# Two more half tiles of weights made during the first product, graph rows ahead of the experts, four places for gathered rows

**Profiler page.** How to read it: one execution, slowest core, us unless ns; L and a number is a source line. 1 busy time by engine, 2 the same in 40 slices (tenths; PEclk the granted TensorE clock), 3 DMA queues, 4 the chain that set the end, 5 groups by cost and what they waited for, 6 DMA issues and landing times. The chain is left out here.

```text
span 872.0 us, 10529 instructions
## 1 busy us (share of the span) xinstructions
PE 730.4 (84%) x2824; PEld 442.2 (51%) x2824; DVE 522.6 (60%) x1070; ACT 514.2 (59%) x525; POOL 393.0 (45%) x333
## 2 busy tenths in 40 slices
PE   6999999999977883999869977579989887989760
PEld 2444445544457772885434433245433377878650
DVE  5465545483735511668598998898977466113242
ACT  0075763275944450448799999967699643545330
POOL 2500002167811577465688510010588216776664
PEclk9999999999979995999979989889999998989885
DMA  9999999757983574787748856546971134778672
GB/s 351 402 422 425 426 424 422 318 170 244 344 292 109 152 228 129 212 232 237 266 156 280 300 185 206 188 145 197 308 263 36 37 113 144 234 223 249 187 232 62
DMA packets 87897, 208.07 MB, mean 239 GB/s; under 512 B 13216, under 2 KB 63936, under 8 KB 71584
## 3 DMA queue, kind: packets, MB, share of 16 engines
q1 hardware_dynamic: 61632, 159.36, 52.0%
q0 software_dynamic: 10512, 24.57, 8.5%
q10 hardware_dynamic: 15696, 23.47, 7.9%
HBM read 165.93 MB, written 41.42 MB: 238 GB/s over the span
## 5 line engine op out<-in xcount | busy, mean ns | idle before, releaser
L1254 PE MATMUL bank<-slot,XS 128*128 128x512 f32 x1024 | 460.9, 607 | 22.7 <-ACT slot L1111 12.7
L1254 PEld LDWEIGHTS bank<-slot,XS 128*128 128x128 f32 x1024 | 196.5, 196 | 264.7 <-issue 231.7
L1097 ACT ACTIVATE slot<-slot,tiny 128x2048 f32<-128x2048 f32 x64 | 127.6, 1993 | 118.0 <-DVE slot L612 118.0
L487 POOL DMA_INDIRECT xs_d<-XNR,sli x128 | 166.0, 1297 | 63.6 <-issue 37.4
L504 POOL DMA_INDIRECT AG<-ys_d,sli x128 | 161.2, 1259 | 59.4 <-issue 40.0
L617 DVE SCALAR_TENSOR_TENSOR slot<-slot 128x2048 f32<-128x2048 f32 x64 | 146.4, 2287 | 41.5 <-ACT slot L1099 41.5
L441 POOL TENSOR_TENSOR rs<-ve,nhalf 128x4 f32<-128x4 f32 (+1 forms) x29 | 39.0, 1345 | 276.8 <-DVE ve L568 276.7
L612 DVE SCALAR_TENSOR_TENSOR slot<-slot 128x2048 f32<-128x2048 f32 x64 | 146.2, 2284 | 22.6 <-PE bank L1254 22.6
L1123 ACT ACTIVATE hT<-bank,b1s 128x256 f32<-128x256 f32 x198 | 82.9, 470 | 110.2 <-PE bank L1367 110.2
L1111 ACT ACTIVATE slot<-slot,minus 128x2048 f32<-128x2048 f32 x64 | 127.3, 1988 | 1.4 <-DVE slot L617 1.4
L1367 PE MATMUL bank<-xT,w1x 128*128 128x256 f32 x396 | 112.3, 409 | 14.6 <-DMA w1x<-in_w1b 7.9
(11 more groups left out here) (116 smaller groups left out, 368.8 us busy)
## 6 DMA issues: line engine op xcount, KB each, us to landing
slot<-in_adj_t SPq DMA_DIRECT2D x105, 1024.0 KB, 6.7
xb<-xs_d ACTq DMA_DIRECT2D x99, 128.0 KB, 3.2
ys_d<-yb SPq DMA_DIRECT2D x99, 128.0 KB
sens_d<-slot ACTq DMA_DIRECT2D x10, 1024.0 KB, 9.0
slot<-sens_d SPq DMA_DIRECT2D x10, 1024.0 KB, 4.8
w1x<-in_w1b SPq DMA_DIRECT2D x53, 128.0 KB
xs_d<-yb POOLq DMA_DIRECT2D x2, 2944.0 KB, 17.6
w1x<-in_w1a SPq DMA_DIRECT2D x46, 128.0 KB
```

The lines of the kernel that those rows point to most:

```text
L487: pool.indirect_dma_start(out=xs_d[BUF[g]], out_offset=bass.IndirectOffsetOnAxis(ap=sli[h][:, k, j:j + 1], axis=0), in_=XNR[:, j, :], in_o ...
L1097: nc.scalar.activation(v, v, ACT.Ln, bias=tiny[:, :]).then_inc(logged, 1)
L1254: ins = nc.tensor.matmul(bank[:, 4 * (p % 2) + b, :], XS[:, t, :], slots[s][:, b * BK:(b + 1) * BK], start=i == 0, stop=i == T - 1)
```

**Starting point.**

| stretch, us | what runs in it | length | PE busy | ACT busy | DVE busy | POOL busy |
|---|---|---|---|---|---|---|
| 160 to 200 | pass 1 | 40 | 40.00 | 25.80 | 31.23 | 19.16 |
| 270 to 310 | experts of half 0 | 40 | 33.09 | 20.43 | 18.21 | 15.91 |
| 310 to 340 | from experts 0 to experts 1 | 30 | 13.54 | 8.14 | 3.39 | 22.99 |
| 460 to 500 | passes 2 and 3 | 40 | 38.51 | 36.08 | 36.54 | 26.79 |
| 540 to 580 | passes 2 and 3 | 40 | 28.79 | 36.20 | 35.08 | 3.12 |
| 620 to 660 | pass 3 | 40 | 36.82 | 36.18 | 34.06 | 33.91 |
| 740 to 800 | experts of halves 2 and 3 | 60 | 54.46 | 29.77 | 12.79 | 44.95 |
| 840 to 872 | the last gathers and sums | 32 | 2.80 | 0.84 | 9.79 | 18.04 |

**Task.**

```python
def _L0_gnn_ref(x, adj, kernel, bias, beta):
    scale = jnp.reciprocal(jnp.sum(adj, axis=1) + beta)
    agg = adj @ x + beta[:, None] * x
    return scale[:, None] * agg @ kernel + bias

def _L1_gnn_ref(z, dist_matrix, W, B):
    def sensitivity(r, mu, sigma):              # mu = 1.0, sigma = 0.5
        return jnp.exp(-(1.0 / r - 1.0 / mu) ** 2 / (2.0 * sigma * sigma))
    msg = z @ W + B
    weights = jnp.where(dist_matrix < 1.0, sensitivity(dist_matrix, 1.0, 0.5), 0.0)
    return weights @ msg

# _L0_ffn_ref (gelu), _L1_ffn_ref (relu): logits, top 2 of 8 experts, softmax of the
# two, h = act(x @ W1[e] + b1[e]), y = h @ W2[e] + b2[e], sum of the two weighted y
x = x + _L0_gnn_ref(_layernorm(x), adj, ...)
x = x + _L0_ffn_ref(_layernorm(x), ...)
x = x + _L1_gnn_ref(_layernorm(x), adj, ...)
x = x + _L1_ffn_ref(_layernorm(x), ...)
```

**Change tried.** It has three parts. Two more half tiles (tiles 10 and 11 of pass 1, `LATER`) are put at the head of pass 1; their weights are worked out from step 8 of pass 1 on, stored to DRAM, and fetched in pass 2. So pass 1 makes 12 half tiles' weights, one every two steps, and the last one's square and last exponential stand behind the evacuation of the pass. Then, in the expert stages of halves 0 and 2, the graph rows of the next half are all issued ahead of the first expert block, and its statistics, norm, logits and routing are each moved forward among the blocks. Last, gathered rows of the second layer get four places, two of them in the space of the normalised rows, and a gather waits for the sums of a place only when that place is used again.

```diff
@@ -55,18 +55,25 @@
     SAVED = [t for t in ORDER[0] if HT <= t < HT + 10]
     for i in range(T):
         ORDER[3].append(SAVED[i // 3] if i % 3 == 0 and i < 30 else own3.pop(0))
+    LATER = [10, 11]
+    ORDER[1] += LATER
     for i in range(KEEP):
         ORDER[1] += [HT + i, i]
-    ORDER[1] += list(range(HT + KEEP, T)) + [10, 11, 12] + LATE
-    ORDER[2] = list(range(KEEP)) + LATE + [10, 11, 12] + list(range(HT, T))
+    ORDER[1] += list(range(HT + KEEP, T)) + [12] + LATE
+    ORDER[2] = list(range(KEEP)) + LATE + [12] + list(range(HT, T))
+    for i, t in enumerate(LATER):
+        ORDER[2].insert(HT + 2 + 4 * i, t)
     UNITS = [(p, t) for p in range(4) for t in ORDER[p]]
     kept = [T + ORDER[1].index(t) for t in list(range(KEEP)) + LATE]
     kept_at = {2 * T + i: u for i, u in enumerate(kept)}
     stored_by = {(0, t): ORDER[0].index(t) for t in SAVED}
-    fetched = [p == 3 and t in SAVED for p, t in UNITS]
+    NP = len(stored_by)
+    stored_by.update({(1, t): T + ORDER[1].index(t) for t in LATER})
+    fetched = [p >= 2 and (HALF[p], t) in stored_by for p, t in UNITS]
     EARLY = list(stored_by.values()) + kept[:KEEP]
     NE = len(EARLY)
-    NP = len(stored_by)
+    BEGIN = 8
+    over_by = {u: u + 7 if u < T else T + BEGIN + 2 * (k - NP) + 9 for k, u in enumerate(stored_by.values())}
     SENS = EARLY + [u for u in range(2 * T + KEEP, 4 * T) if not fetched[u]]
 
 
@@ -84,7 +91,7 @@
             s = slot_of[kept_at[u]]
             before_of.append(None)
         else:
-            while storing and storing[0] + 7 <= u:
+            while storing and over_by[storing[0]] <= u:
                 w = storing.pop(0)
                 free.append((slot_of[w], w))
             s, b = free.pop(0)
@@ -122,7 +129,8 @@
         hT = [sb(f"hT{s}", [P, 2, SL]) for s in range(2)]
         yb = [sb(f"yb{s}", [P, 2, D]) for s in range(NY)]
         zeros = yb[NY - 1][:, :, :].rearrange("p s d -> p (s d)")
-        YL = [AG[:, s * BK * 2:(s + 1) * BK * 2].rearrange("p (k j d) -> p k j d", k=2, d=D) for s in range(2)]
+        YL = [v[:, s * BK * 2:(s + 1) * BK * 2].rearrange("p (k j d) -> p k j d", k=2, d=D)
+              for v in (AG, XNR[:, :, :].rearrange("p j d -> p (j d)")) for s in range(2)]
         XL = [XNR[:, 4 * s:4 * s + 4, :] for s in range(2)]
         xTf = [sb(f"xTf{s}", [P, BK]) for s in range(2)]
 
...
@@ -305,6 +313,12 @@
             if (kind, g) in BY_V:
                 return xtf_v, 4 * BY_V.index((kind, g)) + q + 1
             return xtf_ready, 4 * BY_A.index((kind, g)) + q + 1
+
+        def gathered(n):
+            if n < 2 * NQ:
+                return n % 2, 128 * (n // 2 + 1)
+            s = n % 4
+            return s, 128 * ((NQ if s < 2 else 0) + (n - 2 * NQ) // 4 + 1)
 
         def front_no(g, q):
             return 4 * g + q
@@ -497,14 +511,21 @@
                     pool.wait_ge(bias_ready, 2 if h < 2 else NG)
                     for s in range(NY):
                         pool.wait_ge(y_sent[s], 16 * len([i for i in range(blk_no(g + 1, 0)) if i % NY == s]))
-                if n >= 2:
+                s = gathered(n)[0]
+                if n >= 3 * NQ:
+                    pool.wait_ge(combined, 4 * (n - 3))
+                elif n >= 2 * NQ + 2:
+                    for e in range(NG):
+                        if HALF_OF[e] == 3:
+                            pool.wait_ge(x_sent[e], 16 * 2 * TILES[e])
+                elif n >= 2:
                     pool.wait_ge(combined, 4 * (n - 1))
                 for k in part:
                     for j in range(4):
                         pool.indirect_dma_start(
-                            out=YL[n % 2][:, k, j, :], out_offset=None, in_=ys_d[BUF[g]],
+                            out=YL[s][:, k, j, :], out_offset=None, in_=ys_d[BUF[g]],
                             in_offset=bass.IndirectOffsetOnAxis(ap=sli[h][:, k, 4 * q + j:4 * q + j + 1], axis=0),
-                            bounds_check=ROOM[BUF[g]] * SL - 1, oob_is_err=False).then_inc(yl_in[n % 2], 16)
+                            bounds_check=ROOM[BUF[g]] * SL - 1, oob_is_err=False).then_inc(yl_in[s], 16)
 
             def fill(i):
                 v = xs_d[i].rearrange("(p s) d -> p (s d)", p=P)
@@ -813,10 +834,11 @@
                 n = 4 * g + q
                 if q == quads(group(g, q))[0]:
                     dve.wait_ge(gates_done, group(g, q) + 1)
-                dve.wait_ge(yl_in[n % 2], 128 * (n // 2 + 1))
+                s, count = gathered(n)
+                dve.wait_ge(yl_in[s], count)
                 for j in range(4):
                     a = 4 * q + j
-                    nc.vector.scalar_tensor_tensor(xtile(g, a), YL[n % 2][:, 0, j, :], gate[g][:, 0, a:a + 1], xtile(g, a),
+                    nc.vector.scalar_tensor_tensor(xtile(g, a), YL[s][:, 0, j, :], gate[g][:, 0, a:a + 1], xtile(g, a),
                                                    ALU.mult, ALU.add).then_inc(first_add, 1)
 
             def combine_second(g, q):
...
@@ -919,19 +941,26 @@
                     place(0)
                     bias_rows(0)
                     gates(0)
-                if r >= 9 and r % 2 and (r - 9) // 2 < KEEP:
-                    mask(NP + (r - 9) // 2)
-                if r >= 11 and r % 2 and (r - 11) // 2 < KEEP:
-                    squared(NP + (r - 11) // 2)
+                k = NP + (r - BEGIN) // 2
+                if r >= BEGIN and r % 2 == BEGIN % 2 and k < NE:
+                    mask(k)
+                    if k > NP:
+                        squared(k - 1)
             evacuate(1)
+            squared(NE - 1)
 
             def experts(g, extra):
                 if g in ROWS_BY_V:
                     rows_out(g, 0)
                     rows_out(g, 1)
                 if g in (0, 2):
-                    add_graph(HALF_OF[g] + 1, 0)
-                    add_graph(HALF_OF[g] + 1, 1)
+                    h = HALF_OF[g] + 1
+                    add_graph(h, 0)
+                    add_graph(h, 1)
+                    front_stats(h, 0)
+                    add_graph(h, 2)
+                    front_stats(h, 1)
+                    add_graph(h, 3)
                 for i in range(NBK[g]):
                     if g in ROWS_BY_V:
                         rows_out(g, i + 2)
@@ -941,27 +970,25 @@
             def beside_front(g, i):
                 h = HALF_OF[g] + 1
                 if i < 2:
-                    add_graph(h, i + 2)
+                    front_stats(h, i + 2)
                 if i < 4:
-                    front_stats(h, i)
-                if 1 <= i < 5:
-                    normalise("F", h, i - 1)
-                if 3 <= i < 7:
-                    logit_out(h, i - 3)
-                if i == 6 and h == 1:
+                    normalise("F", h, i)
+                if 2 <= i < 6:
+                    logit_out(h, i - 2)
+                if i == 5 and h == 1:
                     choose(1)
-                if i == 8 and h == 1:
+                if i == 7 and h == 1:
                     place(1)
                     bias_rows(1)
                     gates(1)
-                if i == 5 and h == 3:
+                if i == 4 and h == 3:
                     choose(3)
-                if i == 7 and h == 3:
+                if i == 6 and h == 3:
                     place(3)
                     bias_rows(3)
                     gates(3)
                     choose(4)
-                if i == 9 and h == 3:
+                if i == 8 and h == 3:
                     place(4)
                     bias_rows(4)
 
@@ -1167,13 +1194,16 @@
                     if k:
                         sensitivity(k - 1)
                         store_sensitivity(k - 1)
-                if r >= 9 and r % 2 and (r - 9) // 2 < KEEP:
-                    invert(NP + (r - 9) // 2)
-                if r >= 11 and r % 2 and (r - 11) // 2 < KEEP:
-                    sensitivity(NP + (r - 11) // 2)
+                k = NP + (r - BEGIN) // 2
+                if r >= BEGIN and r % 2 == BEGIN % 2 and k < NE:
+                    invert(k)
+                    if k > NP:
+                        sensitivity(k - 1)
+                        store_sensitivity(k - 1)
             for b in range(4):
                 rows_load(0, b)
             evacuate(1)
+            sensitivity(NE - 1)
             act.preload_act_table_set("gelu_and_others")
 
             def experts(g, extra):
@@ -1192,8 +1222,8 @@
                     extra(g, i)
 
             def beside_front(g, i):
-                if i in (2, 3, 4, 5):
-                    columns_out("F", HALF_OF[g] + 1, i - 2)
+                if i in (1, 2, 3, 4):
+                    columns_out("F", HALF_OF[g] + 1, i - 1)
 
             def beside_combine(g, i):
                 if i in (10, 15, 20):
@@ -1396,18 +1426,16 @@
 
             def experts(g, extra):
                 if g in (0, 2):
-                    graph_rows(HALF_OF[g] + 1, 0)
+                    for q in range(NQ):
```

(35 more changed lines are left out.)

**Forecast.** Three bounds were taken where the change acts, with ScalarE pacing the second product and GpSimd's gathers the tail. 873.3 - 10 + 3 - 3 - 6 - 2 = 855 us, range 845 to 867.

**After the run.** Run time stayed within half a per cent, up by 0.49%.

The kernel after the change takes 876.32 us (median of 20 runs, 873.77 to 881.66), the kernel before 872.72 us in as many runs (867.86 to 876.57). The ratio is 1.0049 with a 95% interval of 1.0034 to 1.0064: half a per cent slower, where 855 us were forecast.

The account below looks back on a forecast made before the run.

Parts of the forecast that it names:

- ScalarE sets the pace in the second product, so two half tiles fewer take 10 us: Second product, 500 to 580 us: ScalarE bounds; two half tiles fetched instead save 2 x 5.9 = 11.8 us, counted as 10.
- The move costs 3 us ahead of the first expert blocks: First product's second half: 11.8 us of ScalarE work moves in, most fits; 3 us delay ahead of the first expert blocks.
- Graph rows first gives the 3 us back, and 2 us more at the fourth half: Expert stages: second half's routing one block earlier returns 3 us; fourth half's earlier routing starts GpSimd's sends about 2 us sooner.
- Four places give 6 us of the tail: Tail, GpSimd's 64 gathers: four places let gathers run ahead, saving 6 of 10.0 us idle for combined rows.
- The strongest way to a slower kernel: Half tiles behind first product +12, graph rows +3 per expert start, second product gives 6, tail 6: 879 us; slower 0.06.

**Why the prediction was wrong.**

The main cause: of three gains counted, the largest was not there and one was a loss. Moving two half tiles' weights out of the second product was to give 10 us and alone made the kernel 1.0039 times as long (1.0012 to 1.0065); graph rows ahead of the experts were to pay for themselves and give 2 us more, and alone made it 1.0065 times as long (1.0036 to 1.0094); only the four places for gathered rows gave most of what was counted, 0.9958 (0.9932 to 0.9985) or 4.6 us by the medians where 6 were forecast. In the traces the second product took 294.8 us before and 293.4 us after the change: 1.4 us won of the 10.

**"ScalarE sets the pace in the second product, so two half tiles fewer take 10 us": this step failed.** It took ScalarE's busy share of one stretch (38.88 of 40 us at 500 to 540 us) for the whole stage. That stretch lies behind a meeting point: at position 22 of the third pass (its 23rd half tile) VectorE copies a message product of TensorE, and TensorE starts that product 96.6 to 97.7 us behind the second product's first matmul in the traces of all six kernels, whether ScalarE's work was taken away ahead of it or not. It goes through its half tiles in order, with hardly a gap (38.5 of 40 us busy from 460 to 500 us before, 38.8 after), once a wait of 8 to 10 us that ends at about 445 us, for rows that VectorE normalises, is over. Up to there ScalarE was just in time in the kernel before (VectorE came to the copy 1.6 us after the product had ended), and its load looked like a limit. The two half tiles were fetched at positions 18 and 22, so the work they saved lay ahead of the meeting point: in the trace after the change VectorE waits 5.76 us for the message product and ScalarE 7.35 us for the mask behind it, and 28 half tiles are left to work out from there on, as many as before. With the same two half tiles fetched at positions 26 and 27, 26 were left, and the kernel took 866.24 us against 874.99 us with positions 18 and 22. There the second product took 286.5 us, 8.3 less than before, so the estimate of 10 us was near the right size for the work; it was the place that made it worth next to nothing.

In the trace VectorE does not pass over the copy that waits to do the mask behind it, whose half tile had landed by about 491 us (its transfer was issued by 485.2 us, and these took at most 5.7 us to land). The Trainium skill says so of the engine too: "TensorE: Matmul & The Clock Gate", section "Architectural detail: the array is 16× 32×32, not 1× 128×128", calls VectorE's and ScalarE's queues strictly first in, first out, and the trace agrees, with those 5.76 us.

**"The move costs 3 us ahead of the first expert blocks": neither confirmed nor refuted.** With the two half tiles alone VectorE's first sum of graph rows behind pass 1 came at 250.4 us instead of 247.0, but the first expert block's second matmuls only 0.2 us later and the routing 0.1 us later; a kernel that does nothing different up to there had its routing 1.1 us sooner, so such differences are within the spread of the traces. In the whole change those matmuls came 6.5 us later, where the new order of graph rows alone made it 2.9: TensorE then waits 5.31 us for that late sum, and the other rounds of graph rows follow before any expert work begins. The sum of the prediction took the two costs one by one.

**"Graph rows first gives the 3 us back, and 2 us more at the fourth half": this step failed.** It counted the one block of about 4 us by which the routing was moved forward, and left out what TensorE does meanwhile. With this order alone, the second matmuls of the first expert block of the third half started 6.1 us later: three waits of 0.88 to 1.23 us between the four groups of graph rows, no expert work to fill them, and then expert matmuls at half the clock (four took 2.05 us instead of 1.10). The routing moves forward among the expert blocks, so a late first block delays it too: measured from the end of the fourth pass it was done 2.7 us later (34.6 us against 31.9), not 2 us sooner, and the sends and gathers behind it went with it, 5.2 us at the last gather. At the first product's end the order alone did give the 3 us back (the routing was done 44.2 us behind the end of the second pass instead of 47.6); together with the late weights of that pass it did not, the routing was then done 50.8 us behind it.

**"Four places give 6 us of the tail": right in the mechanism and, in the trace, in size.** Alone they shortened the stretch from the first to the last gather by 6 us (from 94.0 to 88.0 us), and no gather waited for combined rows any more; as forecast, part of those 10.0 us passed to the wait for the last half's expert results, which grew from 3.2 to 6.0 us. The time of the kernel fell by 4.6 us. In the whole change this is what brings a kernel that is 6.9 us late at its last expert result back to 0.6 us at its last gather.

The strongest way to a slower kernel had been named with the four rounds of graph rows in it, at 3 us a front; but it was given 0.06, and even there the saving in the second product was put at 6 us.

**What to carry to other kernels.**

An engine that is busy for 38.88 of 40 us in one stretch need not be what the whole stage waits for. Follow it back to the last point where the engines wait for each other in program order, and ask whether the work that is taken away lies behind that point; here moving two fetches from positions 18 and 22 to 26 and 27 changed the time by 8.75 us. Putting a chain of short round trips ahead of the main loop "to start it sooner" takes away the work that filled its gaps: price the delay of the loop, and of all that is paced by the loop, before counting the gain.

**What the hardware showed.**

After the round trips of the graph rows TensorE ran at the lower of its two clock levels. In the run with the graph rows first alone, busy time in three stretches of 6 us shows it (the clock is the number before the last two):

```profile
693.00:699.00 6.00, 3.02 (x19) 2.15 (x17) 4.26 (x20) 0.84 (x2) 1.04 (x1) 0.94 0.01 3
699.00:705.00 6.00, 4.58 (x13) 3.14 (x12) 3.10 (x15) 1.88 (x5) 2.09 (x2) 0.50 0.04 14
705.00:711.00 6.00, 5.32 (x43) 5.00 (x42) 4.13 (x20) 2.55 (x6) 1.03 (x1) 0.99 0.37 106
```

TensorE was busy for 3.02 of 6 us, and then the granted clock was 0.50, that is 1.2 GHz of 2.4, until 705 us. In the kernel before it was 1.00 from 694 to 712 us, with 4.64 of the first 6 us busy. So the waits were paid for twice.

A gather on GpSimd took 1.00 us with VectorE idle and up to five times as long, by the profile's spans, beside VectorE's large products. GpSimd's timeline after, with VectorE in two products of 128 x 2048 from 465.99 to 470.5 us and idle from 471.1 to 474.6 us:

```profile
466.23 5.12 POOL L525 DMA_INDIRECT AG<-ys_d,sli  x1 [0.30 <-issue]
471.66 1.00 POOL L525 DMA_INDIRECT AG<-ys_d,sli  x1 [0.30 <-issue]
472.96 1.00 POOL L525 DMA_INDIRECT AG<-ys_d,sli  x1 [0.30 <-issue]
```

This is seen side by side, and no run took VectorE's work away to show it as the cause.
